# A four-stage graph network on one core: the target's factor folded into earlier ones, and the weighting of gathered rows placed on ScalarE

**Trace summary.** One profiled execution on the slowest core, in us unless ns is written; L12 is line 12 of the kernel. 1 busy time (PEld: TensorE's weight loads), 2 busy tenths in 40 slices (PEclk: granted clock), 3 DMA queues, 4 the chain that ended last, 5 costly groups with the idle time before them and its releaser, 6 DMA issues.

```text
span 2749.8 us, 22499 instructions
## 1 busy us (share of the span) xinstructions
PE 970.3 (35%) x5713; PEld 684.1 (25%) x5713; DVE 1744.6 (63%) x3728; ACT 459.3 (17%) x931; POOL 1934.2 (70%) x2016
## 2 busy tenths in 40 slices
PE   0360000011158487777633333332132024433331
PEld 0350000011147354444322222221022012221221
DVE  4200000288869387778878888888788858866752
ACT  0120000000026233333211111111221101111100
POOL 6777777777734677777457776776777557777776
PEclk9985555555558788888855555555555556766665
DMA  5980000011102111111022222222122200000000
GB/s 112 208 265 10 2 2 2 9 15 14 15 9 33 55 32 36 36 36 36 23 53 64 60 58 64 57 64 62 33 51 52 42 9 8 7 7 7 8 8 9
DMA packets 191198, 115.06 MB, mean 42 GB/s; under 512 B 143281, under 2 KB 170690, under 8 KB 191105
## 3 DMA queue, kind: packets, MB, share of 16 engines
q1 hardware_dynamic: 128897, 92.70, 12.3%
q0 software_dynamic: 56448, 21.37, 5.6%
q10 hardware_dynamic: 5760, 0.02, 0.1%
HBM read 70.36 MB, written 48.83 MB: 43 GB/s over the span
## 4 chain that ended last, share of the span: by engine, by line
POOL 47%; issue 22%; DVE 18%; POOLq 5%; DVEq 4%; ACT 2%; PE 2%; DMA 1%; SPq 0%; ACTq 0%
POOL Z L442 26%; POOL P L442 7%; POOL aug L468 7%; POOL out L557 7%; DVEq L793 4%; POOLq L507 1%; DVE turned_ L919 1%; DVE banks L1234 1%; DVE banks L1244 1%; DVE msg L941 1%; DVE wide L1263 1%; DVE dsum L1232 1%; DVE dsum L1250 1%; DVE dvar L1238 1%; DVE msg L1330 1%
## 5 line engine op out<-in xcount | busy, mean ns | idle before, releaser
L442 POOL DMA_INDIRECT P<-tab_o,i_safe x392 | 387.1, 987 | 150.1 <-issue 122.7
L442 POOL DMA_INDIRECT Z<-tab_o,i_ptr x196 | 205.6, 1049 | 97.6 <-issue 59.5
L442 POOL DMA_INDIRECT Z<-tab_b,i_ptr x196 | 203.1, 1036 | 66.5 <-issue 62.0
L442 POOL DMA_INDIRECT P<-tab_r,i_safe x196 | 192.1, 980 | 71.5 <-issue 61.1
L557 POOL DMA_INDIRECT out<-P,i_out x196 | 196.8, 1004 | 59.7 <-issue 59.7
L442 POOL DMA_INDIRECT Z<-aug,i_src x196 | 192.6, 982 | 63.1 <-issue 61.1
L442 POOL DMA_INDIRECT Z<-x,i_dst x196 | 186.8, 953 | 68.3 <-issue 61.7
L1421 PE MATMUL banks<-wide 128*32 128x33 f32 x784 | 45.7, 244 | 532.0 <-DVE wide L1046 532.0
L468 POOL DMA_INDIRECT aug<-trow,i_aug x196 | 190.0, 969 | 61.1 <-issue 61.1
L1020 DVE TENSOR_TENSOR sw<-scal,Z 128x14 f32<-128x14 f32 x14 | 2.8, 199 | 340.1 <-DMA Z<-aug,i_src 340.1
L1518 PE MATMUL bank<-idn,dx 128*128 128x128 f32 x200 | 52.5, 427 | 402.3 <-DMA dx<-x 402.3
(11 more groups left out here) (295 smaller groups left out, 3207.0 us busy)
## 6 DMA issues: line engine op xcount, KB each, us to landing
aug<-wide SPq DMA_DIRECT2D x31, 450.0 KB
dx<-x SPq DMA_DIRECT2D x40, 320.0 KB, 3.1
out<-wide SPq DMA_DIRECT2D x40, 320.0 KB, 2.2
wide<-x SPq DMA_DIRECT2D x31, 400.0 KB
wide<-etype SPq DMA_DIRECT2D x13, 896.0 KB, 5.0
tab_o<-P SPq DMA_DIRECT2D x28, 224.0 KB, 2.0
P<-tab_o,i_safe POOLq DMA_INDIRECT x392, 2.4
Z<-x,i_dst POOLq DMA_INDIRECT x196
```

The lines of the kernel that those rows point to most:

```text
L442: nc.gpsimd.indirect_dma_start(to(t), None, table, bass.IndirectOffsetOnAxis(ap=index[:, c, t:t + 1], axis=0), bounds_check=limit, oob_is_ ...
```

**Old kernel.**

| | us |
|---|---|
| median of three runs | 2746.66 |
| the profiled execution | 2751.52 |
| its span | 2749.8 |
| VectorE busy | 1744.6 (63%) |
| GpSimd busy | 1934.2 (70%) |
| TensorE busy | 970.3 (35%) |
| ScalarE busy | 459.3 (17%) |

**Reference program.**

```python
edge_index = jnp.stack([src, dst])
x = _layernorm(x + _L0_gnn_ref(x, src, dst, edge_weight, W, b, gamma, beta))     # GCN, batch norm, relu
x = _layernorm(x + _L1_gnn_ref(x, weight, w_comp, ..., src, dst, edge_type_86))  # relational attention
x = _layernorm(x + _L2_gnn_ref(x, edge_index, edge_weight))                      # propagation, 3 passes
x = _layernorm(x + _L3_gnn_ref(x, edge_index, edge_weight1, attr3, attr5, W))    # tensor product

# _L0: the GCN's sum over edges
norm = dinv[s] * w * dinv[d]
msg = xw[s] * norm[:, None]
out = jax.ops.segment_sum(msg, d, num_segments=n)

# _L2: one pass of three, ALPHA = 0.9
norm = deg_inv_sqrt[row] * edge_weight * deg_inv_sqrt[col]
msg = norm[:, None] * out[row]
agg = jax.ops.segment_sum(msg, col, num_segments=num_nodes)
out = jnp.clip(agg * ALPHA + (1.0 - ALPHA) * y, 0.0, 1.0)
```

**Patch.** The inverse root of the target's degree is multiplied into the edge weights (`dis` and `dinv` now hold the product with `weight`), so stage A no longer multiplies its sums by `dinv` and transposes them straight into `P`, and the propagation no longer multiplies by `dis`. In B the layer norm is done by VectorE alone, with one buffer, and GpSimd only adds the carries. In R the reciprocal of the deviation (`invert`) stands after the next pair's dot products; the list of GpSimd is written otherwise but has the same order. In O1 to O3 the gathered rows are multiplied by `norm2` on ScalarE (`weigh`), 14 activations of 128 x 32 a pair into one of two buffers, ahead of the dense step's activations in its list.

```diff
...
         ysum, yvar, ystd, yr = (sb(n, [128, 2 * PT]) for n in ("ysum", "yvar", "ystd", "yr"))
-        yc_b = (yc, wide[:, 2 * PAIR:2 * PAIR + 2 * PT * D].rearrange("p (t f) -> p t f", f=D))
-        yr_b = (yr, sb("yr2", [128, 2 * PT]))
         sw = sb("sw", [128, PT])
...
         stored = each("stored", "B R O1 O2 O3")
+        weighed = each("weighed", "O1 O2 O3")
+        slots = (msg, msg2)
         turned = each("turned", "B R H")
...
 
-            def complete(c):
-
-                if c < PAIRS - 1:
-                    carry_of = gl[:, 0, c].unsqueeze(1).broadcast_to([128, PT, D])
-                    nc.gpsimd.tensor_tensor(msg[:, :, :], over(later[:, c]), carry_of, ALU.mult)
-                    pool.drain()
-                    nc.gpsimd.tensor_tensor(P[:, c], P[:, c], msg[:, :, :], ALU.add).then_inc(pair_added, 1)
-                    pool.drain()
-                elif c < PAIRS:
-                    pool.sem_inc(pair_added, 1)
-
             pool.wait_ge(heads_kept, 1)
-            for c in range(4):
-                complete(c)
-            for c in range(PAIRS):
-                pool.wait_ge(root_b, c + 1)
-                by_side = yr_b[c % RING][:, :].rearrange("p (t h) -> p t h", h=2).unsqueeze(3).broadcast_to([128, PT, 2, D])
-                nc.gpsimd.tensor_tensor(Z[:, c, :, SRC:].rearrange("p t (h f) -> p t h f", f=D), paired(yc_b[c % RING]), by_side,
-                                        ALU.mult).then_inc(stored["B"], 1)
-                complete(c + 4)
+            for c in range(PAIRS - 1):
+                carry_of = gl[:, 0, c].unsqueeze(1).broadcast_to([128, PT, D])
+                nc.gpsimd.tensor_tensor(msg[:, :, :], over(later[:, c]), carry_of, ALU.mult)
+                pool.drain()
+                nc.gpsimd.tensor_tensor(P[:, c], P[:, c], msg[:, :, :], ALU.add).then_inc(pair_added, 1)
+                pool.drain()
+            pool.sem_inc(pair_added, 1)
             for q in range(2):
...
             for c in range(PAIRS - 1):
+                if c:
+                    scale_r(c - 1)
                 center_r(c)
...
                     gather_r(c + AHEAD)
-                scale_r(c)
+            scale_r(PAIRS - 2)
             for name, prev, table in (("O1", "R", tab_r), ("O2", "O1", tab_o1), ("O3", "O2", tab_o2)):
...
 
-            def root(name, c, n=2 * PT, yc=yc):
+            def root(name, c, n=2 * PT):
                 for h in range(2):
...
                         fetch_b(c + 2)
-                    root("B", c, 2 * PT, yc_b[j])
+                    root("B", c)
             rounds(act, b_round)
...
 
+            def weigh(name, c, r, j):
+
+                hold(act, stored[name], c - 1)
+                hold(act, gathered[name][j], GATHER * (r + 1))
+                for t in range(PT):
+                    op = nc.scalar.activation(slots[j][:, t, :], chunk(P, c)[:, t, :], ACT.Copy, scale=norm2[:, at(c), t:t + 1].rearrange("p c t -> p (c t)"))
+                op.then_inc(weighed[name], 1)
+
             act.wait_ge(stored["R"], PAIRS)
...
                         c = RING * r + j
+                        weigh(name, c, r, j)
                         for k in dense_steps(name, c, r, j):
...
             settle()
-            v.tensor_scalar(dis[:, :, :], dis[:, :, :], ALPHA, None, ALU.mult)
-            v.tensor_scalar(dinv[:, :, :], dinv[:, :, :], -1.0, None, ALU.mult)
-            settle()
+            v.scalar_tensor_tensor(dis[:, :, :], dis[:, :, :], ALPHA, weight, ALU.mult, ALU.mult)
+            v.scalar_tensor_tensor(endinv[:, :, :], endinv[:, :, :], -1.0, dinv[:, :, :], ALU.mult, ALU.mult)
+            settle()
+            v.scalar_tensor_tensor(dinv[:, :, :], dinv[:, :, :], -1.0, weight, ALU.mult, ALU.mult)
             for c in range(PAIRS - 1):
-                v.scalar_tensor_tensor(later[:, c], home[:, c], PAIR * (c + 1) - 0.5, dinv[:, c], ALU.is_gt, ALU.mult)
+                v.tensor_scalar(later[:, c], home[:, c], PAIR * (c + 1) - 0.5, None, ALU.is_gt)
 
...
                 settle()
-                v.transpose(flat(am), afm)
+                v.transpose(flat(P[:, c]), afm)
                 settle()
...
                     hold(dve, gathered["A"][j], GATHER * (r + 1))
-                    v.tensor_tensor(sw[:, :], col(weight, c), extra(c, 3), ALU.mult)
-                    v.tensor_tensor(col(norm2, c), col(weight, c), extra(c, 1), ALU.mult)
+                    v.tensor_tensor(sw[:, :], col(dinv, c), extra(c, 3), ALU.mult)
+                    v.tensor_tensor(col(norm2, c), col(dis, c), extra(c, 1), ALU.mult)
                     v.tensor_copy(col(i_ptr, c), extra(c, 0))
...
                     back_out(c)
-                    v.tensor_tensor(msg2[:, :, :], am, over(col(dinv, c)), ALU.mult)
-                    settle()
-                    v.tensor_copy(chunk(P, c), msg2[:, :, :])
                     hold(dve, gram_used, c)
-                    v.tensor_copy(gr[:, 0, :, 1:], msg2[:, :, :])
+                    v.tensor_copy(gr[:, 0, :, 1:], P[:, c])
                     v.tensor_copy(gr[:, 1, :, 1:], chunk(Z, c, DST))
-                    v.tensor_tensor(gl[:, 0], msg2[:, :, :], over(col(ends, c)), ALU.mult)
+                    v.tensor_tensor(gl[:, 0], P[:, c], over(col(ends, c)), ALU.mult)
                     v.tensor_tensor(gl[:, 1], chunk(Z, c, DST), over(col(minus, c)), ALU.mult).then_inc(gram_set, 1)
...
 
+                if name == "B" and not last(c + 1):
+                    normalise(c + 1)
                 hold(dve, std_set[name], c + 1)
...
 
-            def center_b(c, j):
-
-                w = yc_b[j]
-                v.tensor_reduce(ysum[:, :], y[:, :], AX.X, ALU.add)
-                settle()
-                v.tensor_scalar(ysum[:, :], ysum[:, :], 1.0 / D, None, ALU.mult)
-                settle()
-                if c >= 2:
-                    dve.wait_ge(stored["B"], c - 1)
-                for h in range(2):
-                    e = slice(h * PT, (h + 1) * PT)
-                    v.tensor_tensor(w[:, e], y[:, e], over(ysum[:, e]), ALU.subtract).then_inc(centered["B"], 1)
-                for h in range(2):
-                    e = slice(h * PT, (h + 1) * PT)
-                    dve.wait_ge(squared["B"], 2 * c + h + 1)
-                    op = v.tensor_reduce(yvar[:, e], yq[:, e], AX.X, ALU.add)
-                op.then_inc(var_set["B"], 1)
-                if not last(c + 1):
-                    normalise(c + 1)
-                dve.wait_ge(std_set["B"], c + 1)
-                v.reciprocal(yr_b[j][:, :], ystd[:, :]).then_inc(root_b, 1)
-                settle()
-
+            def b_round(r):
+                for j in range(RING):
+                    c = RING * r + j
+                    layer_norm("B", c, both(c)).then_inc(stored["B"], 1)
+                    settle()
             normalise(0)
             settle()
-            for c in range(PAIRS):
-                center_b(c, c % RING)
+            rounds(dve, b_round)
 
...
 
+            def invert(c):
+
+                if c >= 0:
+                    dve.wait_ge(std_set["R"], c + 1)
+                    v.reciprocal(yr[:, 0:PT], ystd[:, 0:PT]).then_inc(root_set, 1)
+
             def norm_last(c):
...
                     sum_over_blocks(c)
-                    if c:
-                        dve.wait_ge(std_set["R"], c)
-                        v.reciprocal(yr[:, 0:PT], ystd[:, 0:PT]).then_inc(root_set, 1)
                     sum_out(c)
...
                         dots(c + 1)
+                        invert(c - 1)
                         settle()
                     else:
+                        invert(c - 1)
                         v.tensor_tensor(agg[:, :, :], agg[:, :, :], cur[:, j], ALU.add)
...
                             dense_first(k)
-                        hold(dve, gathered[name][j], GATHER * (r + 1))
-                        v.tensor_tensor(msg[:, :, :], chunk(P, c), over(col(norm2, c)), ALU.mult)
-                        settle()
+                        msg = agg = slots[j]
+                        hold(dve, weighed[name], c + 1)
                         for k in dense:
                             dense_spread1(k)
-                        sum_in_blocks(c)
+                        sum_in_blocks(c, msg)
                         for k in dense:
...
                             dense_second(k)
-                        sum_out(c)
-                        v.tensor_tensor(agg[:, :, :], agg[:, :, :], over(col(dis, c)), ALU.mult)
+                        sum_out(c, msg)
                         for k in dense:
                             dense_spread2(k)
-                        settle()
                         v.scalar_tensor_tensor(msg[:, :, :], chunk(Z, c, DST), 1.0 - ALPHA, agg[:, :, :], ALU.mult, ALU.add)
```

(4 more changed lines are left out.)

**Estimate beforehand.** Limits differed by stage: VectorE against GpSimd's gathers in dense steps and propagation, VectorE in normalisation, GpSimd in attention's steady pairs. Terms 1.2 + 4.5 + 2.5 - 2 + 2.4 = 8.6 us less gave 2738 us, between 2727 and 2753.

**After the run.** The kernel now needs 0.74% less time.

The changed kernel took 2728.16 us in the median of four runs (2724.14 to 2730.86), the kernel before 2747.57 us in four runs beside it: a ratio of 0.9926, 95% interval [0.9909, 0.9943], so 19.4 us less by the medians. The profiled execution took 2730.86 us, with a span of 2728.7 us; that is 21.1 us less than the span of before.

What follows compares the result with a forecast made beforehand.

Steps and rivals of the forecast that it cites:

- Setup of the rows: Stage folding the factor: a multiplication and a copy leave each pair, but gathers pace it; only the last pair gains, 1.2 us.
- Normalisation: First layer's normalisation, bound by VectorE: 7.19 us a pair falls to about 6.9; 4 us less plus 0.5 us of hand-over.
- Attention: Attention stage: VectorE's deviation wait moves behind the next dot products; GpSimd bounds steady pairs, only last ones gain, about 2.5 us.
- ScalarE needs 3.2 us a pair: Propagation: weighting takes 14 short ScalarE operations of an estimated 0.22 us each, about 3.2 us, hidden behind the dense step.
- First pass: even; second pass: 2 us more: Propagation: gathers bound pairs, last pair's 3.2 us stand bare, 2 us more each; first pass wins back 2 us VectorE lag.
- Third pass: Last propagation pass, bound by VectorE: ten dense pairs give 5.4 us, four bare ones take 3; 2.4 us less.
- The way to slower: Propagation: ScalarE late in every pair, dense square waits; 0.8 us over 42 pairs gives 2757 us; slower at 0.13.

**Why the prediction was right in its direction and its range, and too small in its sum.**

The main cause of the measured 19.4 us: the factor folded into the edge weights takes one product of 626 ns out of VectorE's list in every pair of the propagation, and VectorE's list bounded the third pass and the end of the first. The fold alone brought 2747.65 us to 2731.02 us, 16.6 us less, 13.8 of them in the passes by the traces. The second part is the reciprocal in the attention stage, alone worth 7.5 us (2740.1 us). What was moved to ScalarE takes some of it back: with the weighting on VectorE again the kernel took 2722.61 us instead of 2728.16 us. The time lies inside the range of 2727 to 2753 us, by 1.2 us, and the forecast gain of 8.6 us was less than half of the measured one. Step by step:

- **Setup of the rows: 1.2 us less.** Right. The last pair of that stage ends 1.1 us earlier (the first copy behind it, on ScalarE, starts at 789.67 us instead of 790.77 us), and the other pairs hide behind the gathers.

- **Normalisation: 4.5 us less.** Wrong. The forecast took 7.19 us before and 6.9 us after for every pair, and neither holds for all of them. (Its 6.9 us also need both rows of the subtraction, 1073 and 1187 ns; with the 1073 ns alone its terms give 7.05 us.) What it left out is GpSimd's carries, two operations a pair that add the carried sum to `P`. Before, one pair of carries stood beside each of VectorE's pairs 2 to 10, and there VectorE's pair took 7.19 us; pairs 11 to 13 had none beside them, though GpSimd's product of 1.70 us ran there too, and took 5.60, 5.96 and 5.60 us. So the slow subtractions met the carries and not, as the forecast had it, the product. VectorE's timeline before, across that border, with the two subtractions of a pair in one line:

```profile
870.19 1.09 DVE L1124 TENSOR_REDUCE ysum<-y 128x28 f32<-128x896 f32 x1
871.99 2.75 DVE L1132 TENSOR_TENSOR wide<-y,ysum 128x448 f32<-128x448 f32 x2
...
877.39 1.09 DVE L1124 TENSOR_REDUCE ysum<-y 128x28 f32<-128x896 f32 x1
879.18 1.16 DVE L1132 TENSOR_TENSOR yc<-y,ysum 128x448 f32<-128x448 f32 x2
...
882.99 1.09 DVE L1124 TENSOR_REDUCE ysum<-y 128x28 f32<-128x896 f32 x1
```

In the changed kernel GpSimd makes all carries without a pause, the last at 823.56 us. VectorE's first three pairs meet them and take 8.05, 8.30 and 8.00 us; later ones take 6.25 to 6.47 us where nothing else holds them:

```profile
809.43 1.09 DVE L1093 TENSOR_REDUCE ysum<-y 128x28 f32<-128x896 f32 x1
810.59 2.59 DVE L1096 SCALAR_TENSOR_TENSOR yc<-ysum,y 128x448 f32<-128x448 f32 x2
...
815.82 1.67 DVE L1110 SCALAR_TENSOR_TENSOR Z<-yc,yr 128x896 f32<-128x896 f32 x1
817.73 1.08 DVE L1093 TENSOR_REDUCE ysum<-y 128x28 f32<-128x896 f32 x1 [0.24 <-issue]
...
848.33 1.09 DVE L1093 TENSOR_REDUCE ysum<-y 128x28 f32<-128x896 f32 x1 [0.43 <-issue]
849.49 1.16 DVE L1096 SCALAR_TENSOR_TENSOR yc<-ysum,y 128x448 f32<-128x448 f32 x2
...
853.40 1.09 DVE L1110 SCALAR_TENSOR_TENSOR Z<-yc,yr 128x896 f32 x1 [0.18 <-issue]
854.58 1.09 DVE L1093 TENSOR_REDUCE ysum<-y 128x28 f32<-128x896 f32 x1
```

So the stage as a whole gains nothing. From the start of the first pair to that of the last it takes 87.4 us with the stage as before (in the kernel with the factor folded alone) and 87.8 us with the new one (in the changed kernel with the weighting on VectorE, where VectorE waited for TensorE for 0.2 us only). With the stage alone put back to GpSimd's product and two buffers the changed kernel took 2727.48 us, the same.

TensorE comes on top. In the changed kernel the same stretch took 91.1 us, and the three pairs from 825.74 us on took 6.97, 8.60 and 7.03 us instead of the 6.49, 6.25 and 6.48 us of the kernel with the weighting on VectorE. In the middle one VectorE waited for TensorE:

```profile
836.57 0.61 DVE L1116 SCALAR_TENSOR_TENSOR y<-bank,Z 128x448 f32<-128x448 f32 x1
839.09 0.62 DVE L1116 SCALAR_TENSOR_TENSOR y<-bank,Z 128x448 f32<-128x448 f32 x1 [1.90 <-PE bank L1436]
```

The busy times from 820 to 840 us in the changed kernel (the window and its length, PE, PEld, DVE, ACT, POOL, then the granted clock as a share of full speed, DMA share, GB/s):

```profile
820.00:840.00 20.00, 19.34 (x91) 17.77 (x92) 16.02 (x25) 9.66 (x21) 4.25 (x4) 0.50 0.16 25
```

TensorE is busy for 19.34 of 20 us at a granted clock of 0.50, its level of 1.2 GHz. The clock moves this stage by itself: with the factor folded alone, where stage B's code is that of before, TensorE was busy for 76.67 us between 793 and 905 us at a mean clock of 0.84, against 84.97 us at 0.77 before, and the stage after it began 7.7 us earlier, of which the fold's work in the setup accounts for 1.1.

- **Attention: 2.5 us less.** The mechanism was right, its size was not: 6.3 us in the trace of the changed kernel, 7.3 us with this edit alone. The forecast counted VectorE's delay once, and it is lost in each of the last two pairs: the last three stores of GpSimd before the stage's end came 31.61 and 29.35 us apart before and 29.12 and 26.00 us after. In these pairs the loop runs through both engines. GpSimd's timeline of the kernel before, where the product waits for the reciprocal, and the next pair's centring then waits for VectorE's sum:

```profile
1351.57 1.01 POOL L532 TENSOR_TENSOR Z<-yc,yr 128x448 f32<-128x448 f32 x1 [18.25 <-DVE yr L1204]
1354.34 1.64 POOL L516 TENSOR_SCALAR y<-y 128x448 f32<-128x448 f32 x1 [1.75 <-DVE y L1209]
```

And VectorE's in the same kernel, two pairs:

```profile
1319.64 0.24 DVE L1204 RECIPROCAL yr<-ystd 128x14 f32<-128x14 f32 x1 [4.77 <-ACT ystd L684]
...
1324.67 1.22 DVE L1197 TENSOR_TENSOR ca<-wide,att 128x224 f32<-128x224 f32 x1 [0.28 <-ACT att L662]
1351.25 0.24 DVE L1204 RECIPROCAL yr<-ystd 128x14 f32<-128x14 f32 x1 [2.25 <-ACT ystd L684]
...
1356.28 1.22 DVE L1197 TENSOR_TENSOR ca<-wide,att 128x224 f32<-128x224 f32 x1 [0.28 <-ACT att L662]
```

VectorE's next pair began 5.0 us after each reciprocal, since the sum's last part, the addition and the dot products stood behind it. After the change they stand ahead of it; VectorE and GpSimd in the changed kernel:

```profile
1317.27 0.24 DVE L1160 RECIPROCAL yr<-ystd 128x14 f32<-128x14 f32 x1 [0.88 <-ACT ystd L674]
1318.79 0.71 DVE L1183 TENSOR_TENSOR ca<-wide,att 128x224 f32<-128x224 f32 x1 [1.28 <-ACT att L652]
```

```profile
1346.71 0.94 POOL L520 TENSOR_TENSOR Z<-yc,yr 128x448 f32<-128x448 f32 x1 [17.72 <-DVE yr L1160]
1347.83 1.33 POOL L504 TENSOR_SCALAR y<-y 128x448 f32<-128x448 f32 x1 [0.18 <-issue]
```

Only 1.5 us lie between the reciprocal and the next pair. The pair that began at 1324.67 us begins at 1318.79 us, 5.9 us earlier, where GpSimd's last gather of the stage had been only 2.7 us earlier. The steady pairs did not gain, as forecast: their stores came 32.45 us apart before and 32.56 us after.

- **ScalarE needs 3.2 us a pair.** Right in the sum, by luck in its term. The forecast had 14 times 0.22 us from a lone operation of 214 ns. One activation takes 306 ns, and the next one starts 213 ns after it; 14 of them in the third pass:

```profile
2184.12 3.06 ACT L742 ACTIVATE msg<-P,norm 128x32 f32<-128x32 f32 x14
```

The Trainium skill, "ScalarE: Activation LUTs", in its section "What ACT_TABLE_LOAD costs", gives 186 ns + 0.833 ns an element, 93 ns more for an operand by pointer, and an overlap of 93 ns; for 32 elements that makes an estimate of 306 ns for one and 3.07 us for 14, and the trace agrees with both.

- **First pass: even; second pass: 2 us more.** Wrong on both: -3.2 and -1.4 us. The bare wait for ScalarE is there: between the last gather of a pass and the first of the next GpSimd idles for 14.1 us in the changed kernel and for 11.3 us with the weighting on VectorE. Before, it idled for 14.9 us behind the first pass and 12.4 us behind the second, so VectorE's lag was 3.6 us in the first, not 2, and 1.1 us in the second, not none. And the largest failure in these passes is the pace of the gathers, which the forecast took as fixed: from the first issue to the last the changed kernel took 249.7 and 249.2 us, the one before 252.0 and 252.2 us. Why the pace moved is in the last section. The gap and the pace together (-0.8 and -2.3 us, then +1.7 and -3.0 us) are the measured -3.2 and -1.4 us within 0.1 us.

- **Third pass: ten pairs give 5.4 us, four take 3, so 2.4 us less.** The right way, short in the sum: -4.4 us. VectorE's timeline of the changed kernel in a bare pair and in a dense one:

```profile
2184.56 0.63 DVE L1108 SCALAR_TENSOR_TENSOR Z<-yc,yr 128x448 f32<-128x448 f32 x1
2187.21 0.65 DVE L917 STREAM_TRANSPOSE turned_<-msg 128x448 f32<-128x448 f32 x1 [2.02 <-ACT msg L742]
```

```profile
2014.80 0.83 DVE L1219 SCALAR_TENSOR_TENSOR banks<-dsum,banks 128x640 f32<-128x640 f32 x1
2016.47 0.82 DVE L1223 TENSOR_REDUCE dvar<-wide 128x20 f32<-128x640 f32 x1 [0.84 <-ACT wide L705]
```

Both waits are the ones forecast. ScalarE weights the next pair only after the deviation of this one, so the last three pairs, which are bare, went from a mean of 12.44 to 12.79 us, and the first pair, bare too, lost 0.3 us as well. In a dense pair the square is uncovered; the pair fell from a mean of 21.53 us to 20.95 us, 0.58 us, forecast 0.54. Ten times 0.58 less 1.1 and 0.3 are the 4.4 us: the four bare pairs are the term that was mis-sized, 1.4 us in place of 3. The fold alone took 9.3 us off this pass, 0.66 us a pair. Against the kernel with the weighting on VectorE, the weighting on ScalarE costs 5.7 us here: 4.3 us in the four bare pairs and only 1.4 us in the ten dense ones.

- **The way to slower, ScalarE late by 0.8 us in each of 42 pairs.** ScalarE does come late, but it costs much in the four bare pairs of the third pass only, 1.1 us each against the weighting on VectorE, and 0.14 us in each dense one. Its 2757 us do not come out of the terms given either: 33.6 us more and the 8.2 us gained in the three stages ahead of the passes make 2772 us.

- **Tensor product stage: not in the forecast.** It fell by 2.5 us. Its code is unchanged; it took 529.1 and 529.4 us in the kernel before and in the one with the late reciprocal alone, and 524.6 to 526.6 us in the six traced kernels with the fold. GpSimd issues 392 gathers and scatters there without a pause, and the traces put the difference into their durations: what they took beyond 0.944 us each adds up to 32.3 us before and 30.0 us after. Why the fold should shift these was not tested and stays open.

In the spans, then, the gap between the 8.6 us forecast and the 21.1 us measured is made of the attention stage (3.8 us), the first and the second pass (3.2 and 3.4), the third (2.0) and the last stage (2.5), less 2.2 us of the normalisation and 0.1 of the setup. The attention's term is the largest single miss; the pace of the gathers makes 5.3 us of the two passes' 6.6.

**What to carry to other kernels.**

Look for the operation that can be folded into a factor computed once; where a pass is bound by an engine's list, that is worth its whole duration in every pair, while moving an operation to another engine pays only if that engine can do it before the next wait ends, and behind the last transfer of a pass nothing hides it. In a loop through two engines, put what the next round waits for ahead of a wait for the other engine. Before shortening one engine's list in a stage, time its first, middle and last rounds apart: a round can be long only because of what another engine does beside it, and work that is moved away lengthens the rounds that it then meets. Compare the list with TensorE's busy time in windows too, at its lower granted clock.

**What the runs showed of the hardware.**

- The issue of a gather on GpSimd takes 0.944 us, and up to 1.79 us when it begins during certain operations of VectorE. This sets the pace of the first two passes: in both of them and in all eight traces, the time from the first to the last of the 196 issues is 244.8 to 245.8 us plus what they took beyond 0.944 us each. That excess was 7.1 and 7.0 us before, 4.8 and 4.1 us in the changed kernel, 7.3 and 6.8 us with the weighting on VectorE. In the first pass of the kernel before all but 0.2 us of it falls on gathers that overlap operations that read two tensors from SBUF (the scan at L919, 2.5 us; the sums at L938, 1.8 us; the products by `dis` and `norm2`, 0.8 us; the sum at L1334, 0.3 us) or the clip at L1345, which reads one and writes SBUF (1.4 us). The 78 gathers beside none of these, among them those beside the dense step's operations with an operand in PSUM, have the 0.2 us.

- What counts is whether the gather begins inside the operation. Over the first two passes of all traces, the 182 gathers that had begun before a scan took at most 0.954 us, and the 106 that began 0.10 to 0.85 us into one all ended 1.84 to 1.85 us after the scan's start, 0.75 us behind its end, however late they had begun. With the product by `norm2` (0.62 us) the end was fixed at 1.43 to 1.45 us. A gather in the changed kernel, 0.34 us into the scan, ends at 1465.71 us, 1.85 us after the scan's start:

```profile
1463.86 1.09 DVE L919 TENSOR_TENSOR_SCAN turned_<-cont,turned_ 128x448 f32<-128x448 f32 x1 [0.19 <-issue]
```

```profile
1464.20 1.51 POOL L442 DMA_INDIRECT P<-tab_r,i_safe  x1 [0.30 <-issue]
```

The same of the kernel before, with the product by `norm2`:

```profile
1756.14 0.62 DVE L1319 TENSOR_TENSOR msg<-P,norm 128x448 f32 x1
```

```profile
1756.29 1.29 POOL L442 DMA_INDIRECT P<-tab_o,i_safe  x1 [0.30 <-issue]
```

The Trainium skill, "SBUF — State Buffer", in its section "Who interferes with whom", says that a VectorE instruction with two SBUF inputs contends with a GpSimd instruction that reads SBUF, and that copies and `tensor_scalar` can take both ports while reductions never contend; the rows agree with that. The product added to VectorE, with two SBUF inputs, brought only 0.3 us of excess in the first pass, where the whole excess was 3.9 us, and the pass did not get longer: few gathers began inside it. So the number of such operations does not set the pace; how many gathers begin inside them does. Why fewer do with the weighting on ScalarE was not tested by a run and stays open.

- VectorE is slowed in its turn. In stage B of the changed kernel the subtraction of 128x448 took 1.15 to 1.36 us beside GpSimd's carries and 0.62 us in the pairs in which GpSimd was idle (line L1096, mean 765 ns), and the product of 128x896 took 1.57 to 1.69 us against 1.09 us.
